# Head-masked copies of q: one GpSimd multiply replaced by four DMAs of the SyncE queue into a zeroed tile

## The chip, the cores and the metric

One core of a Trainium2 chip runs the whole kernel. The metric is the device time of the program in microseconds (us); the number to beat is the median of three runs. TensorE (PE), VectorE (DVE), ScalarE (ACT), GpSimd (POOL) and SyncE (SP) each run their own list of instructions in order and meet at semaphores. SP computes nothing here: it waits on semaphores and issues every DMA of the program.

## The reference, cut to what matters

For 16 batches: layer norm of x (224 rows of 512), 16-head cross attention against a context of 750 rows of 512, a residual, then a second layer norm and a gated feed-forward with block-wise FP4 quantization of activations and weights.

```python
qh = proj(layernorm(x), Wq, bq)         # 16 heads of 32
kh, vh = proj(ctx, Wk, bk), proj(ctx, Wv, bv)
scores = einsum('bhqd,bhkd->bhqk', qh, kh) / sqrt(32)
attn = softmax(scores, axis=-1)
x = x + einsum('bhqk,bhkd->bhqd', attn, vh) @ Wo.T + bo
x = x + ffn(layernorm(x))               # fp4 quantize/dequantize, silu(gate) * up, down
```

The softmax needs, for each head and each row of q, the maximum of its scores over the 750 keys. The change is about an operand of the matmuls that make these scores for the maximum.

## The kernel before, in words

The program has three stages: attention (about 0 to 1565 us), a short preparation of the feed-forward weights, and the feed-forward. The change is in attention alone.

**Tiling.** The 16 heads are 4 groups of 4 heads (`NG`, `HG`); a group fills the 128 partitions with 4 heads of 32 channels. For a group, q is a tile of 128 x 224 and k one of 128 x 750. Each fp32 operand is split into a high and a low part of the fp32r type, so a projection is 12 matmuls.

**Slots.** The work of a batch is four slots, one for each group g. A slot is a list of units sorted by a place between 0 and 12 (`slot_units`, L177; the places are in `PLACES` and `SLOT_PLACES`). Every engine walks the same sorted list and does its own share of each unit. In slot g the kernel makes the final scores and exponentials of group g, the maxima of group g+1 (units `max`, 16 of them, beginning at place 0.15), and the projections k and q of group g+2 (unit `q` between places 6.0 and 7.4). Twelve `score` units stand at places 0 to 11. Group numbers run on into the next batch. A slot takes some 19 to 28 us; four slots are the body of a hardware loop over batches 1 to 14, with the first and the last batch written out around it.

**The masked q.** A `max` unit multiplies one head of q with the k of all four heads in the group, over all 128 partitions at once. So q must be zero outside the 32 partitions of that head. The tile `q_masked` (two buffers, by the parity of the group) holds four such copies side by side, 128 x 4 x 224. Unit `mask_q` (place of `q` plus 0.05) makes it: on POOL, one multiply (L721) of q's high part, repeated four times, by a 0/1 tile `head_mask`. It waits until ACT has written q (L548) and until the last `max` unit that read this buffer is done. PE waits for it (`reached(pe, masked, ...)`, L468) ahead of the first of the 16 `max` matmuls of that group (L470), which stand at the start of the next slot. DVE reduces each result (L611).

**The queue of SP.** In order of place, a slot on SP is: `stack_low` (4 DMAs, L797, place 0.1), a load of a share of feed-forward weights (L773), `stack` (20 DMAs, L803 and L806, place 0.12), which copy k and q of the next group into the stacked operands of the final scores; in slot 0 then `load_ctx` (1500 KB, L780) and `load_x` (448 KB, L784) for the next batch, both at place 2.6; in slot 1 two stores of x1 (L790); in slot 3 a load of x (L787, place 6.6); and at place 11.6 of slots 0, 1 and 3 a store of quantized weights (L777), which waits for DVE. The last batch has no `load_ctx` and no `load_x`. All DMAs go through one hardware queue of SP.

Of the kernel before, what the change touches and what calls it, by code (L numbers as in the profile page):

```python
# [12 lines left out]
F32 = mybir.dt.float32  # L13
# [6 lines left out]
P = 128  # L20
# [235 lines left out]
def attention(nc, ctx, dram, ident, ln_consts, x1, ffn_raw, ffn_quant, batches):  # L256
# [4 lines left out]
    def sb(name, shape, dt=F32):  # L261
        return ctx.enter_context(nc.sbuf_tensor(name, shape, dt))
# [10 lines left out]
    ctx_hi = sb("ctx_hi", [P, KC, SKP], F32R)  # L273
    ctx_lo = sb("ctx_lo", [P, KC, SKP], F32R)
    ones = sb("ones", [P, DK])
    head_mask = sb("head_mask", [P, HG])
    biases = sb("biases", [P, 3, KC])
    bo_rows = sb("bo_rows", [QH, D])
    ctx_raw = sb("ctx_raw", [P, KC, SK])
# [57 lines left out]
    stacked = [sem(f"stacked{i}") for i in range(2)]  # L337
    low_stacked = sem("low_stacked")
    neg_zeroed = sem("neg_max_zeroed")
    head_mask_made = sem("head_mask_made")  # L340
    masked = sem("q_masked")
    fw_loaded = sem("fw_share_loaded")
    small_loaded = sem("small_loaded")
    w_loaded = [sem(f"w_loaded{n}") for n in range(4)]
# [24 lines left out]
    def stack_count(b, t):  # L369

        return (b * (NG // 2) + t // 2 + 1) * 16 * STACK_DMAS

    def low_count(b, t):

# [24 lines left out]
    def _(pe):  # L399
        def body(b, units, proj_last, max_last):  # L400
            proj = mx = 0
            for u in units:
# [46 lines left out]
                elif kind == "xt":  # L449
                    reached(pe, xn_done, 2 * (b + t) + u[2] + 1)  # L450
                    for c in range(KC):
                        last = nc.tensor.transpose(out[:, c * QH:(c + 1) * QH], xn[:, u[2], c * P:(c + 1) * P],
                                                   ident[0:QH, 0:QH])
                    last.then_inc(made["xt"], 1)
                elif kind == "out":
                    reached(pe, lo_done["sum"], count(b, "sum", NG * t + 3))
                    n = 0
                    for g in range(NG):
                        for os_, ws in PASSES:
                            last = nc.tensor.matmul(out[0:QH, :], o_part[os_][:, g, u[2] * QH:(u[2] + 1) * QH],  # L460
                                                    w_hi_lo[W_O][ws][:, g, :], start=(n == 0), stop=(n == 11))
                            n += 1
                    last.then_inc(made["out"], 1)
                elif kind == "max":
                    half, j, kh = u[2] // 8, u[2] % 8 // 2, u[2] % 2
                    if u[2] == 0:
                        reached(pe, hi_done["k"], count(b, "k", t, 1))
                        reached(pe, masked, count(b, "q", t))  # L468
                    lo, hi = KSPLIT[kh], KSPLIT[kh + 1]
                    nc.tensor.matmul(out[0:QH, 0:hi - lo], q_masked[t % 2][:, j, half * QH:(half + 1) * QH],  # L470
                                     k_part[t % 2][0][:, lo:hi], start=True, stop=True).then_inc(made["max"], 1)
                elif kind == "shift":
                    reached(pe, max_negated, count(b, "shift", t, u[2]))
                    nc.tensor.transpose(out[:, 0:QH], neg_max[:, u[2], :],
                                        ident[0:QH, 0:QH]).then_inc(made["shift"], 1)
                elif kind == "score":
                    p, j = u[2], u[3]
                    if p == 0 and j == 0:
                        reached(pe, stacked[t % 2], stack_count(b, t))
                        reached(pe, low_stacked, low_count(b, t))  # L480
                        reached(pe, shift_copied, count(b, "shift", t, 1))
                    reached(pe, exp_done, count(b, "score", t, p, j) - 2)
                    for k in range(2):
                        kt = 2 * p + k
                        last = nc.tensor.matmul(score_bank[j % 2][:, k * SQ:(k + 1) * SQ],  # L485
                                                kstack[t % 2][0:STK, j, kt * KW:kt * KW + P],
                                                qstack[t % 2][:, j, :], start=True, stop=True)
                    last.then_inc(made["score"], 1)
                elif kind == "pv":
                    p = u[2]  # L490
                    reached(pe, exp_done, count(b, "score", t, p, HG - 1))
                    if p == 0:
                        reached(pe, normalized, count(b, "sum", t - 2))
                        if t % 2 == 0:
                            reached(pe, v_copied, count(b, "v", 0, t // 2, KT - 1))
                    for k in range(2):
                        kt = 2 * p + k
                        for j in range(HG):
                            col = (t % 2) * P + j * DK
                            last = nc.tensor.matmul(pv_bank[t % 2][j * DK:(j + 1) * DK, 0:SQ],  # L500
                                                    values[:, t % NG // 2, kt, col:col + DK],
                                                    probs[p][:, j, k, :], start=(kt == 0), stop=(kt == KT - 1),
                                                    skip_group_check=True)

                        for j in range(HG):
                            last = nc.tensor.matmul(pv_bank[t % 2][j * DK:(j + 1) * DK, SQ:2 * SQ], ones[0:KW, :],  # L506
                                                    probs[p][:, j, k, :], start=False, stop=(kt == KT - 1),
                                                    skip_group_check=True)
                    last.then_inc(made["pv"], 1)
                elif kind == "need_w":  # L510
                    pe.wait_ge(w_lo_done, t + 1)
# [84 lines left out]
    def _(dve):  # L596
# [93 lines left out]
                    nc.vector.tensor_tensor(w_hi_lo[t][1][:, :, :], w_raw[t],  # L690
                                            w_hi_lo[t][0][:, :, :].bitcast(F32), ALU.subtract).then_inc(w_lo_done, 1)

        nc.vector.memset(head_mask[:, :], 0.0).then_inc(head_mask_made, 1)
        dve.wait_ge(head_mask_made, 1)
        for j in range(HG):
            nc.vector.memset(head_mask[j * DK:(j + 1) * DK, j:j + 1], 1.0).then_inc(head_mask_made, 1)
        nc.vector.memset(neg_max[:, :, :], 0.0).then_inc(neg_zeroed, 1)
        nc.vector.memset(ones[:, :], 1.0).then_inc(consts_made, 1)
        nc.vector.memset(ln_consts[:, 0:1], -0.5).then_inc(consts_made, 1)
# [6 lines left out]
    def _(pool):  # L706
        def body(b, units, proj_last, max_last):
            for u in units:
                kind, t = u[0], u[1]
                if kind == "norm":  # L710
                    n = 2 * (b + t) + u[2]
                    pool.wait_ge(var_done, n + 1)
                    nc.gpsimd.tensor_tensor(rstd[:, u[2]:u[2] + 1], mean_var[:, u[2], 1:2], ln_consts[0:QH, 1:2],
                                            ALU.add).then_inc(pow_steps, 1)
                    pool.wait_ge(pow_steps, 2 * n + 1)
                    nc.gpsimd.tensor_tensor(rstd[:, u[2]:u[2] + 1], rstd[:, u[2]:u[2] + 1], ln_consts[0:QH, 0:1],
                                            ALU.pow).then_inc(pow_steps, 1)
                elif kind == "mask_q":
                    pool.wait_ge(hi_done["q"], count(b, "q", t))
                    reached(pool, made["max"], count(b, "max", t - 2, 15))  # L720
                    nc.gpsimd.tensor_tensor(q_masked[t % 2][:, :, :],  # L721
                                            q_part[t % 2][0][:, :].unsqueeze(1).to_broadcast([P, HG, SQ]),
                                            head_mask[:, :].unsqueeze(2).to_broadcast([P, HG, SQ]), ALU.mult)\
                        .then_inc(masked, 1)
                elif kind == "add_bias":
                    reached(pool, res_loaded, 16 * (b + t + 1))
                    for h in range(2):
                        nc.gpsimd.tensor_tensor(res[:, h, :], res[:, h, :], bo_rows[:, :], ALU.add)\
                            .then_inc(bias_added, 1)

        nc.gpsimd.memset(ident[:, :], 0.0).then_inc(ident_made, 1)
        for par in range(2):
            nc.gpsimd.memset(kstack[par][0:SHIFT, :, SK:SKP].bitcast(F32), 0.0).then_inc(pads_zeroed, 1)
        for part in ctx_part:
            nc.gpsimd.memset(part[:, :, SK:SKP].bitcast(F32), 0.0).then_inc(pads_zeroed, 1)
        pool.wait_ge(ident_made, 1)
# [1 line left out]
                                base=0, pattern=[[-1, P]], channel_multiplier=1).then_inc(ident_made, 1)  # L738
        pool.wait_ge(consts_made, 3)
        pool.wait_ge(small_loaded, 64)  # L740
        pool.wait_ge(head_mask_made, 1 + HG)
        phases(pool, body)

    @block.sync
    def _(sp):
# [13 lines left out]
        def body(b, units, proj_last, max_last):  # L759
            for u in units:  # L760
# [27 lines left out]
                elif kind == "out":  # L788
                    reached(sp, x1_done, count(b, *u))
                    sp.dma_start(rows(x1, b + t, u[2]), res[:, u[2], :]).then_inc(x1_stored, 16)  # L790
                elif kind == "stack_low":

                    par = t % 2
# [5 lines left out]
                elif kind == "stack":  # L799
                    par = t % 2  # L800
                    for j in range(HG):
# [3 lines left out]
                        for r, qp in enumerate((0, 1, 0)):  # L805
                            sp.dma_start(qstack[par][heads_of[r], j, :].bitcast(F32),  # L806
                                         q_part[par][qp][heads_of[j], :].bitcast(F32)).then_inc(stacked[par], 16)

        phases(sp, body)
        sp.wait_ge(x1_stored, 32 * batches)  # L810
        sp.wait_ge(fw_stored, 48 * batches)
# [472 lines left out]
```

## Time and profile before

| what | value |
|---|---|
| median of 3 runs | 2342.99 us (2341.8 to 2348.76) |
| profiled execution, its own time | 2341.8 us |
| its span, first to last instruction | 2339.8 us |
| mean granted TensorE clock | 0.986 of full |
| PE busy | 2206.3 us, 94% of the span |
| DVE busy | 1802.4 us, 77% |
| ACT busy | 845.3 us, 36% |
| POOL busy | 199.9 us, 9% |
| POOL multiply into q_masked, L721 | 64 times, 107.6 us |
| DMA, 16 engines | 84 GB/s over the span |

The profile is of one execution. Busy time is the union of an engine's instructions. What a wait costs is read from the idle time ahead of an instruction and from what ended it, and only on the engine that bounds the stretch.

### The profile page before, as it was taken

The numbers are of one execution on the slowest core, as the hardware profiler recorded it, in microseconds if no ns is written. First come the engines' busy times: TensorE is split into PE (matmuls) and PEld (weight loads), VectorE is DVE, ScalarE is ACT, GpSimd is POOL, SyncE is SP. The second block draws the span as 40 slices with busy tenths as digits, with TensorE's granted clock in tenths as the row PEclk, the third lists the DMA queues.
The fourth block names the chain that finished last, engine by engine and source line by source line (L and its number), as shares of the span: only waits on it lengthen the run. The fifth ranks groups of instructions, "written<-read, shape, count | busy, mean of one in ns | idle before, by whom it ended". The sixth has DMA issues, their size and how long they took to land. (4 is left out here: it accounts for less than half of the span.)

```text
span 2339.8 us, 50409 instructions
## 1 busy us (share of the span) xinstructions
PE 2206.3 (94%) x17444; PEld 1866.8 (80%) x17444; DVE 1802.4 (77%) x3107; ACT 845.3 (36%) x1677; POOL 199.9 (9%) x226
## 2 busy tenths in 40 slices
PE   5999999999999999999999999975999999999998
PEld 4888788887888888888888788853788888888886
DVE  5767777777677776777767777747999999999986
ACT  4544444454444444444445444433111111111111
POOL 1110111110101101111110110100000000000000
PEclk9999999999999999999999999987999999999999
DMA  5343434434344344343443434325010100100100
GB/s 161 100 119 87 120 84 118 121 81 125 94 108 123 80 124 111 91 116 88 114 121 90 120 85 119 88 75 159 17 38 27 38 29 27 40 27 27 36 18 27
DMA packets 124001, 197.38 MB, mean 84 GB/s; under 512 B 29776, under 2 KB 72272, under 8 KB 121280
## 3 DMA queue, kind: packets, MB, share of 16 engines
q1 hardware_dynamic: 123840, 194.86, 30.0%
q8 instruction: 146, 2.39, 0.5%
q14 instruction: 15, 0.12, 0.0%
HBM read 75.67 MB, written 23.33 MB: 42 GB/s over the span
## 5 line engine op out<-in xcount | busy, mean ns | idle before, releaser
L611 DVE TENSOR_REDUCE row_max<-max_bank 112x1 f32<-112x376 f32 (+1 forms) x1024 | 523.0, 541 | 347.8 <-PE max_bank L470 342.8
L536 ACT ACTIVATE probs<-score_bank 125x448 f32<-125x448 f32 x768 | 404.7, 543 | 319.5 <-PE score_bank L485 311.7
L470 PE MATMUL max_bank<-k_high,q_masked 128*112 128x376 f32 (+1 forms) x1024 | 313.0, 353 | 17.1 <-DVE row_max L611 12.8
L485 PE MATMUL score_bank<-qstack,kstack 100*128 100x224 f32 x1536 | 301.7, 281 | 27.6 <-issue 23.7
L485 PEld LDWEIGHTS score_bank<-qstack,kstack 100*128 100x128 f32 x1536 | 262.6, 190 | 59.6 <-issue 51.6
L1145 ACT ACTIVATE f_act_gate<-gate_bank 128x512 f32<-128x512 f32 (+1 forms) x84 | 47.3, 563 | 516.4 <-PE up_bank L1100 516.4
L500 PE MATMUL pv_bank<-probs,values 125*32 125x224 f32 x3072 | 225.1, 366 | 9.2 <-ACT probs L536 9.2
L1100 PE MATMUL gate_bank<-ffn_gate_hi,f_xqt 128*128 128x512 f32 (+1 forms) x672 | 218.9, 387 | 8.1 <-DVE f_xqt L1206 8.1
L444 PE MATMUL proj_bank<-wv_hi,ctx_hi 128*128 128x256 f32 x768 | 221.2, 288 | 4.3 <-DVE wo_lo L690 4.3
L506 PE MATMUL pv_bank<-probs,ones 125*32 125x224 f32 x3072 | 219.4, 358 | 0.0
L444 PE MATMUL proj_bank<-wv_hi,ctx_lo 128*128 128x256 f32 x768 | 216.6, 282 | 0.0
L444 PE MATMUL proj_bank<-wv_lo,ctx_hi 128*128 128x256 f32 x768 | 216.0, 281 | 0.0
L1124 PE MATMUL down_bank<-ffn_down_hi,f_hqt 128*128 128x512 f32 x616 | 206.2, 401 | 6.6 <-DVE f_hqt L1222 6.6
L1100 PE MATMUL up_bank<-ffn_up_hi,f_xqt 128*128 128x512 f32 (+1 forms) x672 | 212.3, 377 | 0.0
L470 PEld LDWEIGHTS max_bank<-k_high,q_masked 128*112 128x112 f32 x1024 | 161.0, 177 | 62.0 <-issue 30.6
L721 POOL TENSOR_TENSOR q_masked<-q_part,head_mask 128x896 fp32r<-128x896 f32 x64 | 107.6, 1681 | 1106.3 <-ACT q_part L548 1106.3
L424 PE MATMUL proj_bank<-ctx_hi,wk_hi 128*128 128x376 f32 (+1 forms) x512 | 173.7, 339 | 17.8 <-DVE ctx_lo L645 17.8
L544 ACT ACTIVATE k_high<-proj_bank,biases 128x376 fp32r<-128x376 f32 (+1 forms) x128 | 73.6, 575 | 274.6 <-PE proj_bank L424 274.6
L424 PE MATMUL proj_bank<-ctx_lo,wk_hi 128*128 128x376 f32 (+1 forms) x512 | 171.6, 335 | 0.0
L424 PE MATMUL proj_bank<-ctx_hi,wk_lo 128*128 128x376 f32 (+1 forms) x512 | 171.3, 335 | 0.0
L444 PEld LDWEIGHTS proj_bank<-wv_hi,ctx_hi 128*128 128x128 f32 x768 | 146.5, 191 | 4.7 <-DVE wo_lo L690 4.6
L1100 PEld LDWEIGHTS gate_bank<-ffn_gate_hi,f_xqt 128*128 128x128 f32 x672 | 126.2, 189 | 27.9 <-DVE f_xqt L1206 8.5
(121 smaller groups left out, 4166.1 us busy)
## 6 DMA issues: line engine op xcount, KB each, us to landing
kstack<-k_high SPq DMA_DIRECT2D x512, 93.8 KB, 2.2
ctx_raw<-in_ctx SPq DMA_DIRECT2D x16, 1500.0 KB, 6.9
kstack<-k_low SPq DMA_DIRECT2D x256, 93.8 KB, 2.2
qstack<-q_part SPq DMA_DIRECT2D x768, 28.0 KB, 1.9
ffn_quant<-fw_share SPq DMA_DIRECT2D x48, 176.0 KB, 1.9
fw_raw<-ffn_quant SPq DMA_DIRECT2D x33, 256.0 KB, 4.1
xn<-in_x SPq DMA_DIRECT2D x16, 448.0 KB, 7.9
res<-in_x SPq DMA_DIRECT2D x16, 448.0 KB, 4.0
```

Source lines behind the costliest of these rows:

```text
L424: last = nc.tensor.matmul(out[:, 0:hi - lo], w_hi_lo[W_K][ws][:, c, g * P:(g + 1) * P], ctx_part[cs][:, c, lo:hi], start=(n == 0), stop=(n ...
L444: last = nc.tensor.matmul(out[:, 0:256], ctx_part[cs][:, c, kt * KW:kt * KW + P], w_hi_lo[W_V][ws][:, c, half * 256:(half + 1) * 256], sta ...
L470: nc.tensor.matmul(out[0:QH, 0:hi - lo], q_masked[t % 2][:, j, half * QH:(half + 1) * QH], k_part[t % 2][0][:, lo:hi], start=True, stop=Tr ...
L485: last = nc.tensor.matmul(score_bank[j % 2][:, k * SQ:(k + 1) * SQ], kstack[t % 2][0:STK, j, kt * KW:kt * KW + P], qstack[t % 2][:, j, :], ...
L500: last = nc.tensor.matmul(pv_bank[t % 2][j * DK:(j + 1) * DK, 0:SQ], values[:, t % NG // 2, kt, col:col + DK], probs[p][:, j, k, :], start ...
L506: last = nc.tensor.matmul(pv_bank[t % 2][j * DK:(j + 1) * DK, SQ:2 * SQ], ones[0:KW, :], probs[p][:, j, k, :], start=False, stop=(kt == KT ...
L536: nc.scalar.activation(probs[p][:, j, :, :], score_bank[j % 2][0:KW, 0:2 * SQ].rearrange("p (k q) -> p k q", k=2), ACT.Exp, scale=float(DK ...
L544: nc.scalar.activation(k_part[t % 2][0][:, lo:hi], src[:, 0:hi - lo], ACT.Identity, bias=biases[:, 1, t % NG:t % NG + 1]).then_inc(hi_done ...
L611: nc.vector.tensor_reduce(row_max[:, half, j, kh:kh + 1], mbank[0:QH, 0:KSPLIT[kh + 1] - KSPLIT[kh]], AX.X, ALU.max).then_inc(max_reduced, 1)
L721: nc.gpsimd.tensor_tensor(q_masked[t % 2][:, :, :], q_part[t % 2][0][:, :].unsqueeze(1).to_broadcast([P, HG, SQ]), head_mask[:, :].unsquee ...
L1100: last = nc.tensor.matmul(banks[par][:, 0:w], xqt[n % 2][xs_][:, kc, :], ffn[m][ws][:, kc, chunk(c)], start=(k == 0), stop=(k == 11))
L1124: last = nc.tensor.matmul(down_bank[n % 2][:, :], hqt[hs][:, m, :], ffn[2][ws][:, m, :], start=(m == 0 and k == 0), stop=(m == FC - 1 and ...
```

## The change

`mask_q` moves from POOL to SP. Both buffers of `q_masked` are set to zero once, by POOL, at the start. From then on, for each group SP issues four DMAs from SBUF to SBUF, each of 32 partitions x 224 (28 KB): head j's 32 partitions of q's high part go into copy j. The rest of the tile stays zero. The place in the unit list is unchanged. The waits are the same two, now made by SP. SP waits for the two memsets ahead of its first DMA. PE waits on a semaphore for each buffer, counted by 16 for each DMA. The tile `head_mask`, its five DVE memsets and the POOL multiply are gone.

```diff
@@ attention
-    head_mask = sb("head_mask", [P, HG])
...
-    head_mask_made = sem("head_mask_made")
-    masked = sem("q_masked")
+    mask_zeroed = sem("q_mask_zeroed")
+    masked = [sem(f"q_masked{i}") for i in range(2)]
...
+    def mask_count(b, t):
+
+        return (b * (NG // 2) + t // 2 + 1) * 16 * HG
...
@@ tensor, unit "max"
-                        reached(pe, masked, count(b, "q", t))
+                        reached(pe, masked[t % 2], mask_count(b, t))
@@ vector, start
-        nc.vector.memset(head_mask[:, :], 0.0).then_inc(head_mask_made, 1)
-        dve.wait_ge(head_mask_made, 1)
-        for j in range(HG):
-            nc.vector.memset(head_mask[j * DK:(j + 1) * DK, j:j + 1], 1.0).then_inc(head_mask_made, 1)
@@ gpsimd, body
-                elif kind == "mask_q":
-                    pool.wait_ge(hi_done["q"], count(b, "q", t))
-                    reached(pool, made["max"], count(b, "max", t - 2, 15))
-                    nc.gpsimd.tensor_tensor(q_masked[t % 2][:, :, :],
-                                            q_part[t % 2][0][:, :].unsqueeze(1).to_broadcast([P, HG, SQ]),
-                                            head_mask[:, :].unsqueeze(2).to_broadcast([P, HG, SQ]), ALU.mult)\
-                        .then_inc(masked, 1)
@@ gpsimd, start, between the memsets of kstack and of ctx_hi, ctx_lo
+        for par in range(2):
+            nc.gpsimd.memset(q_masked[par][:, :, :].bitcast(F32), 0.0).then_inc(mask_zeroed, 1)
...
-        pool.wait_ge(head_mask_made, 1 + HG)
@@ sync, body, between "out" and "stack_low"
+                elif kind == "mask_q":
+                    sp.wait_ge(hi_done["q"], count(b, "q", t))
+                    reached(sp, made["max"], count(b, "max", t - 2, 15))
+                    for j in range(HG):
+                        sp.dma_start(q_masked[t % 2][heads_of[j], j, :].bitcast(F32),
+                                     q_part[t % 2][0][heads_of[j], :].bitcast(F32)).then_inc(masked[t % 2], 16)
@@ sync, ahead of the first unit
+        sp.wait_ge(mask_zeroed, 2)
         phases(sp, body)
```

The order on SP in slot 0 of the loop, before: the end of the stack, the two loads for the next batch, the store of weights and the next slot's first DMAs. `ctx_raw` is the context of the next batch, `xn` its x.

```order
L803 DMA kstack<-k_high 32x750 x2
L806 DMA qstack<-q_part 32x224 x3
L52 ISA
L780 ISA
L780 DMA ctx_raw<-in_ctx 128x3000
L52 REGISTER_ALU
L784 ISA
L784 DMA xn<-in_x 112x2x512
L776 ISA
L777 DMA ffn_quant<-fw_share 128x352
```

The same place with the change (line numbers are those of the changed kernel):

```order
L802 DMA kstack<-k_high 32x750 x2
L805 DMA qstack<-q_part 32x224 x3
L52 ISA
L773 ISA
L773 DMA ctx_raw<-in_ctx 128x3000
L52 REGISTER_ALU
L777 ISA
L777 DMA xn<-in_x 112x2x512
L785 REGISTER_ALU
L52 ISA
L788 DMA q_masked<-q_part 32x224 x4
L769 ISA
```

The four mask DMAs stand behind the two large loads and ahead of the store of weights. In slots 1, 2 and 3 they stand behind the stack (in slot 1 behind the two stores of x1, in slot 3 ahead of the load of x).

The start of SP's list with the change, with the semaphores that each instruction waits for:

```order
L777 DMA xn<-in_x 112x2x512 [waits q_mask_zeroed]
L758 DMA values<-in_wk 128x2048
L762 DMA biases<-in_bq 128x4
L762 DMA biases<-in_bk 128x4
L762 DMA biases<-in_bv 128x4
L763 DMA bo_rows<-in_bo 112x512
L773 DMA ctx_raw<-in_ctx 128x3000
L758 DMA probs<-in_wq 128x2048
L758 DMA probs<-in_wv 128x2048
L758 DMA values<-in_wo 128x2048 [waits w_lo_done]
L788 DMA q_masked<-q_part 32x224 [waits q_hi_done]
L788 DMA q_masked<-q_part 32x224 x3
```

The first DMA of the program now has a wait, and the first mask stands ahead of the first stack.

## Rows read from the trace of the kernel before

**Rows 1.** Window, us; busy (x) of PE, PEld, DVE, ACT, POOL; clock, DMA, GB/s.
```profile
100.00:1540.00 1440.00, 1391.11 (x13191) 1184.63 (x13187) 1059.51 (x2243) 666.74 (x1359) 163.38 (x146) 0.99 0.40 105
```
**Rows 2.** The mask on POOL: its group on the page.
```profile
L721 POOL TENSOR_TENSOR q_masked<-q_part,head_mask 128x896 fp32r<-128x896 f32 x64 | 107.6, 1681 | 1106.3 <-ACT q_part L548 1106.3
```
**Rows 3.** SP, slot 0 of a loop pass: start, time to issue, DMA.
```profile
640.01 0.36 SPq L780 DMA_DIRECT2D ctx_raw<-in_ctx  x1
640.63 0.35 SPq L784 DMA_DIRECT2D xn<-in_x  x1
645.85 0.36 SPq L777 DMA_DIRECT2D ffn_quant<-fw_share  x1
```
**Rows 4.** PE, first max matmul of slot 1 of the same pass.
```profile
646.25 0.51 PE L470 MATMUL max_bank<-k_high,q_masked 128*112 128x376 f32 x2
```
**Rows 5.** Those DMAs (issued 640 to 641, and 645.8): size, us to landing.
```profile
xn<-in_x SPq DMA_DIRECT2D x1, 448.0 KB, 8.2
...
ffn_quant<-fw_share SPq DMA_DIRECT2D x1, 176.0 KB, 3.7
```
**Rows 6.** The pass with the latest landing: issue, landing, first max matmul.
```profile
832.24 0.35 SPq L784 DMA_DIRECT2D xn<-in_x  x1
...
xn<-in_x SPq DMA_DIRECT2D x1, 448.0 KB, 10.3
...
835.55 0.51 PE L470 MATMUL max_bank<-k_high,q_masked 128*112 128x376 f32 x2
```
**Rows 7.** The pass with the least delay: issue, landing, first max matmul.
```profile
1022.93 0.35 SPq L784 DMA_DIRECT2D xn<-in_x  x1
...
xn<-in_x SPq DMA_DIRECT2D x1, 448.0 KB, 7.2
...
1028.46 0.51 PE L470 MATMUL max_bank<-k_high,q_masked 128*112 128x376 f32 x2
```
**Rows 8.** Landings: two loads of the start, and two kinds over the whole run.
```profile
values<-in_wk SPq DMA_DIRECT2D x1, 1024.0 KB, 5.6
biases<-in_bq SPq DMA_DIRECT2D x1, 2.0 KB, 5.2
...
qstack<-q_part SPq DMA_DIRECT2D x768, 28.0 KB, 1.9
ffn_quant<-fw_share SPq DMA_DIRECT2D x48, 176.0 KB, 1.9
```
**Rows 9.** Slot 2: SP's last stack DMAs, and PE's first max of slot 3.
```profile
686.89 1.86 SPq L806 DMA_DIRECT2D qstack<-q_part  x3
...
696.08 0.51 PE L470 MATMUL max_bank<-k_high,q_masked 128*112 128x376 f32 x2
```
**Rows 10.** PE at the start: the first masked matmul, and its wait of 4.32 us.
```profile
29.80 0.40 PE L470 MATMUL max_bank<-k_high,q_masked 128*112 128x376 f32 x1 [2.39 <-POOL q_masked L721]
...
43.06 0.58 PE L444 MATMUL proj_bank<-wv_hi,ctx_hi 128*128 128x256 f32 x1 [4.32 <-DVE wo_lo L690]
```
**Rows 11.** Granted clock behind PE's idle time, three stretches (columns as Rows 1).
```profile
43.06:45.79 2.73, 2.73 (x12) 2.73 (x13) 0.00 (x0) 0.00 (x0) 0.00 (x0) 0.50 0.35 84
527.90:531.30 3.40, 3.38 (x43) 2.41 (x44) 1.44 (x3) 0.77 (x2) 0.00 (x0) 1.00 0.45 117
622.90:626.30 3.40, 3.40 (x32) 1.90 (x35) 1.00 (x2) 0.54 (x1) 0.00 (x0) 0.50 0.40 89
```
**Rows 12.** DVE's L844 (ns min/median/max), and PE's wait L474 in 100 to 1540.
```profile
L844 DVE TENSOR_SCALAR fw_power<-fw_power x48: 329/333/1058, 72.2 to 1553.1; 128x352 f32<-128x352 f32 x48
...
PE max_bank L474 <- DVE neg_max L616: 3.8, 14, 0.3
```
**Rows 13.** The start on POOL and SP.
```profile
0.74 0.20 POOL L731 MEMSET ident<- 128x128 f32 x1 [0.29 <-POOLq L1259]
0.88 0.16 POOL L733 MEMSET kstack<- 96x16 f32 x2
...
0.74 0.39 SPq L784 DMA_DIRECT2D xn<-in_x  x1
```

## The prediction

> **What bounds the kernel now.** I read the busy time by engine first, then the group of the edited instruction, then SP's timeline beside PE's at the place where the masked tile is first used, and last the landing times of the DMAs. In the attention stage PE is busy 1391.1 of 1440 us [rows 1], so it idles 49 us there in all; DVE is busy 1060 us and POOL 163 us of the same stretch. PE sets the time, and a microsecond that PE loses is a microsecond of the program, because there is almost no idle time in which to catch up. The mask on POOL costs 1.68 us a time, 64 times, and its idle time ahead of it ends with ACT's write of q [rows 2]: it starts as soon as q is there. PE waited for it once in the whole run, 2.39 us at 29.80 us [rows 10]. So the removed work stood beside the bound. The question is whether the new DMAs land before PE comes to them.
>
> **What is removed.** 107.6 us of POOL and five DVE memsets in the first microsecond, none of it waited for but the one time at the start. It has one side effect. The weight quantization on DVE, L844, takes 0.33 us in the median and up to 1.06 us [rows 12]; a slow one lies beside a POOL multiply; 16 of its 48 instances do, one a batch, and 16 of L846 in the same way. Without the multiply DVE gets back some 0.7 us twice a batch. What PE can have of that: the 14 waits of L474 for DVE, 3.8 us in all [rows 12], which come some 3 us behind the slow L844. I take 3.8 us as gain; the ends are 0 and about 11 us (the other waits of PE for DVE in the stage, which stand 8 us behind the slow L846, with DVE idle in between).
>
> **What is added, at the start.** SP waits for two POOL memsets of 896 columns. The 128-column memset lets the next one start after 0.14 us, and two of 16 columns took 0.16 us together [rows 13]; that makes about 0.00085 us a column and 0.8 us a memset (an estimate from these rows), 1.6 us for both, ending near 2.6 us. SP's first DMA moves from 0.74 to about 2.65: +1.9 us. Every first load hangs on it and PE's first matmul on them, so all of it counts. The ends are 1.0 and 3.7 us (each memset as slow as the multiply, 1.68 us). Then the first mask: SP issues such a copy in 0.62 us (three in 1.86, [rows 9]) and it lands 1.9 us behind its issue [rows 8]. Four take 4 x 0.62 + about 1.3 = 3.8 us from q where POOL took 1.8, so PE's first max comes 2.0 us later. DVE was busy until 32.0 us with another operation and could not have reduced it earlier, so I carry 1.1 us of it to the wait at 43.06 [rows 10]; the ends are 0 and 2.
>
> **What is added, in slots 1, 2 and 3.** Four DMAs occupy SP for 2.5 us and land 1.3 us after that. In slot 2 SP's last stack DMA ends at 688.75 and PE first reads the tile at 696.08 [rows 9]: 7.3 us of room for 3.8. Over all passes the room in these three slots is 6.1 to 10.5 us, less 1 to 2 us for the stores of x1 in slot 1. They are hidden. What is queued behind them on SP is a load of x (needed in the next batch), a store that waits for DVE anyway, and the next slot's stack. SP idles 4 us and more ahead of that, so nothing moves.
>
> **What is added, in slot 0.** This is the term that decides. The mask DMAs stand right behind the loads of the next context and x. In the pass of [rows 3] these are issued at 640.01 and 640.63, so the masks could be issued from 641.0, end at 643.5, and by their own 1.9 us land at 644.8, ahead of PE's first max at 646.25 [rows 4]. But they are in the same queue as 1948 KB. x took 8.2 us to land, at 648.8; the store of weights, issued at 645.85, took 3.7 us and landed at 649.5 [rows 5]. In the median of the whole run such a store takes 1.9 us [rows 8]. The clearest row is from the start: the 2 KB of a bias took 5.2 us because it was issued behind 1024 KB [rows 8]. In this queue a small transfer lands behind the large one ahead of it. So the masks land after x, and PE, which reads them at place 0.15 of slot 1, waits.
>
> The Trainium skill would qualify this: "DMA: Bandwidth & Descriptors", in its section on DMA queues, says that descriptors of a ring are consumed in ring order but that completion is not first in, first out for the issuing engine, since a DMA may be spread over fewer than 16 engines. By that a mask DMA could finish earlier than x if it used engines that are done sooner; by the bias row even 2 KB did not. That case is the first rival below.
>
> The delay by pass is the landing of x less the start of the first max. In this pass it is 2.6 us; the largest is 832.24 + 10.3 - 835.55 = 7.0 [rows 6], the smallest 1022.93 + 7.2 - 1028.46 = 1.7 [rows 7]. Read in the same way for the passes of batches 1 to 14: 6.1, 1.9, 3.5, 1.8, 3.8, 2.6, 3.2, 7.0, 5.9, 1.7, 3.8, 3.8, 3.9, 4.4, sum 53.4 us. In batch 0 x lands 8 us ahead of the need (69.0 against 77.4), and the last batch has no loads: 14 waits. The masks land a little behind x: the store behind it landed 0.1 to 1.7 us later; the masks have 112 KB and are queued at once, so I take 0.5 us, and 0.1 us until PE starts. 14 x 0.6 = 8.4. Together 61.8 us, by ends of 54 and 78.
>
> Can PE make it up? Behind the waiting matmul stand all others of slot 1. DVE had no backlog there: it started its reduction 0.37 us behind PE's matmul, after an idle time. So only where DVE itself waited for x in the old order does something come back; I take 1.5 us for all passes.
>
> **The clock.** A PE that idles may restart at half clock. After the wait of 4.32 us the granted clock was 0.50 for 2.7 us of work; of the 14 loop ends with about 1.5 to 2.0 us of idle time, five went this way (622.9) and nine did not (527.9) [rows 10, 11]. In this trace no idle time of PE above 3 us was without such a stretch. 11 of the 14 waits would be above 3 us with the 0.6 added, three near 2.4. Such a stretch takes 2.7 to 3.4 us and loses half of it, 1.3 to 1.7 us. I take 12 x 1.5 = 18 us; the ends are 0 and 28.
>
> **The sum**, on the profiled execution's own 2341.8 us: + 1.9 + 1.1 + 61.8 - 1.5 - 3.8 + 18 = 2419.3. The median of the runs shown is 1.2 us above that execution, less than anything here resolves. I predict 2419 us, 3.2% slower. With the waits but no loss of clock it is 2401, with the low ends of the other terms too, 2385; with the high ends of all 2453.
>
> **Rivals.**
> - The masks are not held up by the loads (the rings let a 28 KB transfer finish early, in about 4 us from 641.0). Then only start and relief remain: 2341.8 + 3.0 - 3.8 = 2341, and with the full relief of 11 us on DVE 2334. This is the case on the other side: its place is L474 and L470's waits for DVE, its price 0.5 us and less a batch, and it decides if the masks land by 646.2. Against it stand the bias row and the store; for it, that no 28 KB copy in the trace was ever issued right behind these loads. 0.10, of which a third would be measurably faster.
> - The masks land late, but PE's loss is partly taken back, by fewer loop-end stalls or DVE waits, or the clock stays up: 2380 to 2402. What speaks for it is the nine loop ends without a loss; against it, that PE has just 49 us of idle time to give, half of it at the loop's end where a branch is the reason. 0.18.
> - The masks are late in more places: the issue itself is slowed while the loads are under way (issues of SP behind them are already a little slower), or the masks land 2 us and more behind x, so each pass loses 2 us more, and slot 1 with its stores is late too. 14 x 2 = 28 us more: about 2447. 0.10.
> - The forecast: 0.62, for 2402 to 2440.
>
> **Numbers.** A measurement of this kernel can tell about 0.3% (7 us) from no change. Faster 0.04, within 0.3% 0.06, slower 0.90. The range leaves out the first rival and half of the third: 2382 to 2440.
>
> **What would show it.** In the profile after, PE has about 14 waits at the first max matmul of slot 1, ended by a DMA into q_masked, 2.3 to 7.6 us each; nearly none in slots 0, 2 and 3. The landing median of the mask DMAs is near 2 us, and its maximum 7 to 10 us. L844 is never above 0.4 us in attention. PE's first matmul comes near 19.7 us instead of 17.84. Mean granted clock falls below 0.986. The prediction is wrong if the masks behind the loads land within 4 us of their issue, or if PE's time in slots 1 shrinks by what it waited.

## The result, and the profile after

The changed kernel took 2423.5 us in the median of 4 runs (2416.3 to 2426.8), the kernel before 2343.8 us (2341.8 to 2348.8). The ratio is 1.0333 with a 95% interval of 1.0301 to 1.0364: 3.3% slower, against a forecast of 2419 us. The direction, the place and the wait are as forecast: PE waits in slot 1 for masks that are late behind the loads. Why they are late was told too simply (experiment 2), and the total is near the forecast partly by luck, since two terms of the sum were off in opposite ways: the waits for the masks were 11 us shorter, the loss by TensorE's clock 16 us larger.

The profiled execution took 2425.1 us. Lines of its page:

```profile
span 2423.2 us, 50583 instructions
## 1 busy us (share of the span) xinstructions
PE 2240.0 (92%) x17444; PEld 1885.2 (78%) x17444; DVE 1764.5 (73%) x3102; ACT 844.4 (35%) x1677; POOL 92.0 (4%) x164
...
L473 PE MATMUL max_bank<-k_high,q_masked 128*112 128x376 f32 (+1 forms) x1024 | 321.1, 361 | 68.3 <-DMA q_masked<-q_part 55.4
...
xn<-in_x SPq DMA_DIRECT2D x16, 448.0 KB, 8.0
q_masked<-q_part SPq DMA_DIRECT2D x256, 28.0 KB, 1.9
```

POOL lost the 107.6 us of [rows 2], and that bought PE 3.8 us at most. The span grew by 83.4 us. PE is busy 33.7 us more with the same 17,444 matmuls, and idle 183.2 us instead of 133.5 (span less busy time), 49.7 more. The matmuls that read the mask have 68.3 us of idle time ahead of them, 55.4 of it ended by a mask DMA. The median landing of the mask DMAs, 1.9 us, gives no hint; the maximum does. The summary of the tile q_masked (instructions, then landing as min/median/max):

```profile
L788 SPq DMA_DIRECT2D q_masked<-q_part x256: 507/591/1585, 30.4 to 1604.6; - x128
L727 POOL MEMSET q_masked<- x2: 841/841/841, 1.0 to 1.7; 128x896 f32 x2
...
DMA to landing us min/median/max: 1.7/1.9/8.4
```

The pass of batch 6 in the changed kernel, the one that [rows 3 to 5] show before. SP's issues, then the landings, then PE:

```profile
670.58 0.34 SPq L773 DMA_DIRECT2D ctx_raw<-in_ctx  x1
671.18 0.35 SPq L777 DMA_DIRECT2D xn<-in_x  x1
671.73 2.56 SPq L788 DMA_DIRECT2D q_masked<-q_part  x4
676.75 0.36 SPq L770 DMA_DIRECT2D ffn_quant<-fw_share  x1
...
xn<-in_x SPq DMA_DIRECT2D x1, 448.0 KB, 8.0
q_masked<-q_part SPq DMA_DIRECT2D x2, 28.0 KB, 6.7
...
679.97 0.66 PE L473 MATMUL max_bank<-k_high,q_masked 128*112 128x376 f32 x1 [2.46 <-DMA q_masked<-q_part]
```

The masks were issued from 0.55 us behind x on and took 6.7 us (median of the two issued within the asked stretch; the last of the four, by itself, 6.2) where such a copy takes 1.9. x landed at 679.2, the last mask at 679.9, PE started at 679.97 after 2.46 us of idle time. The four masks of a group count up one semaphore, so only the landing of the last is certain; it is also the one that PE waits for. What that did to the clock, in four stretches (window, then busy time of PE, PEld, DVE, ACT, POOL; then the granted clock):

```profile
675.00:677.50 2.50, 2.50 (x39) 1.50 (x37) 1.67 (x4) 1.83 (x4) 0.00 (x0) 1.00 0.96 307
677.51:679.97 2.46, 0.00 (x0) 0.00 (x0) 0.00 (x0) 0.54 (x1) 0.00 (x0) 0.88 0.90 243
679.97:686.20 6.23, 6.23 (x41) 4.00 (x42) 2.33 (x6) 0.00 (x0) 0.04 (x1) 0.50 0.43 110
686.20:690.00 3.80, 3.80 (x23) 3.34 (x22) 2.04 (x6) 1.44 (x3) 1.25 (x4) 1.00 0.40 99
```

The clock was full (2.4 GHz) before the wait, half (1.2 GHz) for the 6.2 us behind it, then full again. The wait of 2.46 us cost 2.46 + 6.23 / 2 = 5.6 us (an estimate: at half clock the same matmuls take twice as long). The second part is what the forecast made too small.

### The profile page after: what moved, and what is told of

It reads as the page before. It is cut to its first block and busy times, and to the rows that moved or that the text cites. A ratio compares the mean times of both kernels' runs of the same rounds, so it can differ in the third digit from the quotient of the medians.

```text
span 2423.2 us, 50583 instructions
## 1 busy us (share of the span) xinstructions
PE 2240.0 (92%) x17444; PEld 1885.2 (78%) x17444; DVE 1764.5 (73%) x3102; ACT 844.4 (35%) x1677; POOL 92.0 (4%) x164
## 3 DMA queue, kind: packets, MB, share of 16 engines
q8 instruction: 146, 2.39, 0.4%
## 5 line engine op out<-in xcount | busy, mean ns | idle before, releaser
L473 PE MATMUL max_bank<-k_high,q_masked 128*112 128x376 f32 (+1 forms) x1024 | 321.1, 361 | 68.3 <-DMA q_masked<-q_part 55.4
L503 PE MATMUL pv_bank<-probs,values 125*32 125x224 f32 x3072 | 234.9, 379 | 9.2 <-ACT probs L539 9.2
L509 PE MATMUL pv_bank<-probs,ones 125*32 125x224 f32 x3072 | 232.5, 376 | 0.0
L427 PE MATMUL proj_bank<-ctx_hi,wk_hi 128*128 128x376 f32 (+1 forms) x512 | 176.2, 344 | 20.5 <-DVE ctx_lo L648 20.5
L1100 PEld LDWEIGHTS gate_bank<-ffn_gate_hi,f_xqt 128*128 128x128 f32 x672 | 126.3, 189 | 27.9 <-DVE f_xqt L1206 8.5
L509 PEld LDWEIGHTS pv_bank<-probs,ones 125*32 125x32 f32 x3072 | 105.3, 116 | 53.5 <-issue 12.0
```

The lines of the kernel that those rows point to most:

```text
L427: last = nc.tensor.matmul(out[:, 0:hi - lo], w_hi_lo[W_K][ws][:, c, g * P:(g + 1) * P], ctx_part[cs][:, c, lo:hi], start=(n == 0), stop=(n ...
L1100: last = nc.tensor.matmul(banks[par][:, 0:w], xqt[n % 2][xs_][:, kc, :], ffn[m][ws][:, kc, chunk(c)], start=(k == 0), stop=(k == 11))
```

## The experiments

Each line of a profile named below is of the run's own profiled execution. PE's idle time is span less busy time.

**1. Loads ahead of the weight share and the stack in slot 0 (e1_loads_first).** On the changed kernel:

```diff
-        add((at["load"],) * 2, ("load_ctx", 1), ("load_x", 1))
+        add((0.105, 0.106), ("load_ctx", 1), ("load_x", 1))
```

> The changed kernel with one edit: the loads of the next batch's context and x stand ahead of the stack in slot 0, not behind it, so the masks have 15 us of stack copies between them and the loads. Theory (queue order: the masks wait behind 1948 KB of the same queue): the waits of PE for q_masked in slot 1, 51 us in the changed kernel, fall to under 3 us, the landing maximum of the mask DMAs falls from 8.4 us to under 4, and the time is the kernel before plus the start (2.7 us), less up to 4 us that DVE gives back: 2340 to 2350 us. Rival (the 256 extra DMAs cost by themselves, in SP's issue time or in engine share, wherever the loads stand): PE still loses, 2390 us or more. Second rival (the stack, now queued behind the loads, is late and PE waits for it or for k_low instead): PE has new waits at the scores or at k_lo, 2360 to 2400.

Measured: 2434.8 us, ratio 1.0383 (1.0362 to 1.0404). Theory and second rival missed. The time fits the first rival's number (2390 or more), but not its reason: PE's new waits are for DVE. The waits (engine, line, what it waited for: us, times, longest) and one landing:

```profile
DVE fw_amax L834 <- DMA fw_share<-in_gate: 81.7, 15, 7.2
PE max_bank L473 <- DVE row_max L614: 71.5, 35, 5.7
...
fw_share<-in_gate SPq DMA_DIRECT2D x16, 176.0 KB, 8.7
```

The wait for the masks in slot 1 is gone, as the theory says: 0.33 us in all, where it was 51 in the changed kernel. But the load of the weight share, which stands at place 0.11, had come to stand behind the two large loads. It landed in 8.7 us instead of the 2.4 of the changed kernel, DVE waited 81.7 us for it instead of 3.6, and PE 71.5 us for DVE instead of 11.3. The loads now struck the next small transfer behind them, a place where I had not looked for it.

**2. The masks on another queue (e2_other_queue).** GpSimd issues the four DMAs, at the same place of the list; the loads stay. A one-column multiply ahead of them takes the waits. SP's wait for the zeroed tiles at the start goes too, and PE's first matmul is back at 18.3 us instead of 20.5.

```diff
+                elif kind == "mask_q":
+                    pool.wait_ge(hi_done["q"], count(b, "q", t))
+                    reached(pool, made["max"], count(b, "max", t - 2, 15))
...
+                    for j in range(HG):
+                        nc.gpsimd.dma_start(q_masked[t % 2][j * DK:(j + 1) * DK, j, :].bitcast(F32),
+                                      q_part[t % 2][0][j * DK:(j + 1) * DK, :].bitcast(F32)).then_inc(masked[t % 2], 16)
```

> The changed kernel, but GpSimd issues the four mask DMAs of each group, on its own queue, at the same place in the unit list; the loads stay where they are. SP no longer waits for the zeroed masks at the start. Theory (order within one queue): on another queue the masks of slot 0 don't stand behind the loads. They share the same DMA engines with them, so they land in 2 to 5 us from their issue, and PE's waits in slot 1 fall below 15 us in all: 2345 to 2365 us. Rival (what delays the masks is the bytes in flight on the engines, not the order of a queue): the masks still land after x, 7 us and more behind their issue, PE waits 40 us and more, 2400 or more.

Measured: 2395.2 us, ratio 1.0217 (1.0184 to 1.0249), between the two theories and outside both. Issues and landings of one pass, and PE behind them:

```profile
657.85 0.37 SPq L784 DMA_DIRECT2D ctx_raw<-in_ctx  x1
658.16 2.18 POOL L725 DMA_DIRECT2D q_masked<-q_part  x4 [0.27 <-issue]
658.48 0.35 SPq L788 DMA_DIRECT2D xn<-in_x  x1
...
ctx_raw<-in_ctx SPq DMA_DIRECT2D x1, 1500.0 KB, 7.4
xn<-in_x SPq DMA_DIRECT2D x1, 448.0 KB, 8.6
q_masked<-q_part POOLq DMA_DIRECT2D x4, 28.0 KB, 5.9
...
665.88 0.60 PE L475 MATMUL max_bank<-k_high,q_masked 128*112 128x376 f32 x2 [2.33 <-DMA q_masked<-q_part]
```

In this pass the last mask is there at 665.8, ahead of x (667.1), and it is so in 11 of the 14 passes, where in the changed kernel it never is. But the masks still take 5.9 us (median of the four) against the 1.7 when nothing large is under way. PE's waits in slot 1 fell from 51 to 33 us, 1.2 us a pass.

Most of that is not the queue's order but a side effect of the edit. GpSimd has no loads to issue first, so its last mask goes out 1.4 us behind x (median of the 14 passes) instead of 2.5. From issue to landing it takes 6.1 us, in the changed kernel 6.3. In three passes GpSimd issued it as late behind x as SP does (2.1 to 2.6 us); there it landed 0.2 to 0.3 us behind x, against 0.7 to 0.9 in the changed kernel. So the order within one queue, which the prediction named as the cause, is worth about 0.5 us here. A small copy issued beside 1948 KB of other traffic is slow on either queue. The Trainium skill ("DMA: Bandwidth & Descriptors", on DMA queues) says that an engine takes turns between its queues, a packet at a time. The trace agrees in so far as the masks on their own queue landed a little sooner but paid for the sharing: 5.9 us against 1.7.

**3. The wait filled with matmuls (e3_filled).** On the changed kernel, ahead of PE's wait for the mask:

```diff
+                        if t % NG == 2:
+                            for _ in range(20):
+                                nc.tensor.matmul(out[0:QH, 0:376], k_part[t % 2][0][:, 0:QH],
+                                                 k_part[t % 2][0][:, 0:376], start=True, stop=True)
                         reached(pe, masked[t % 2], mask_count(b, t))
```

> The changed kernel with 20 matmuls of 376 columns added on PE ahead of its wait for the mask in slot 1 of every batch; they write a max bank that the real matmul overwrites. 20 x 0.17 = 3.4 us of work, which fills the wait where there is one and is added where it is shorter. By the waits of the changed kernel the idle time left would be 12 us of 51, and the work that sticks out 15 us. Theory (a good part of the loss is TensorE's clock after the idle time, 34 us of added busy time): the stretches at half clock behind the waits go, the mean granted clock rises from 0.969 to 0.98 or more, and the time is 2423 + 15 - 25 = 2413 us or less. Rival (the clock has nothing to do with these waits): clock stays at 0.97, time 2435 to 2440.

Measured: 2424.0 us, ratio 1.0329 (1.0312 to 1.0346). The same time as the changed kernel, with 320 more matmuls:

```profile
PE 2273.6 (94%) x17764; PEld 1929.7 (80%) x17764; DVE 1761.8 (73%) x3102; ACT 845.3 (35%) x1677; POOL 90.4 (4%) x164
...
L473 PE MATMUL max_bank<-k_high 128*112 128x376 f32 x320 | 57.2, 333 | 0.0
```

The added matmuls took 57.2 us. Without them PE would be busy 2216.4 us, 23.6 less than in the changed kernel, for the same work; the granted clock rose from 0.969 to 0.980. The theory asked for 25 us back and the rival for none. Of the stretches at half clock behind the waits for a mask, 12 in the changed kernel, three are left; those behind the loop's end are eight in both. The total, 2424, lies between the theory (2413 or less) and the rival (2435 or more). Of the 11 us above the theory, nearly 7 are work that sticks out: the added matmuls took 57.2 us instead of 54.4, and PE's idle time fell by 35.4 (183.2 to 147.8) instead of 39. The clock gave back 1.4 us less than asked, and the rest is between the profiled executions and the medians.

**4. The DMAs beside the old mask (e4_dmas_beside).** The kernel before, with the four DMAs at the same places of SP's queue, into tiles `q_copy` that nobody reads.

```diff
+                elif kind == "mask_q":
+                    sp.wait_ge(hi_done["q"], count(b, "q", t))
+                    reached(sp, copied[t % 2], mask_count(b, t - 2))
+                    for j in range(HG):
+                        sp.dma_start(copies[t % 2][heads_of[j], j, :].bitcast(F32),
+                                     q_part[t % 2][0][heads_of[j], :].bitcast(F32)).then_inc(copied[t % 2], 16)
```

> The kernel before, mask on GpSimd and all, and beside it the four DMAs per group at the same places of SP's queue, into tiles that nothing reads and PE doesn't wait for. Theory (the loss is PE's wait for the masks behind the loads, and nothing else of the DMAs): the time stays within 3 us of the kernel before, 2341 to 2348 us. Rival (issue time on SP, or DMA traffic, cost PE something): 2355 or more.

Measured: 2347.7 us, ratio 1.0012 (0.9999 to 1.0025); 3.4 us above the kernel before in the same runs, where I had said 3 and the interval just includes none. The DMAs are late here too, only nobody waits:

```profile
L801 SPq DMA_DIRECT2D q_copy<-q_part x256: 507/590/1687, 27.7 to 1522.1; - x128
...
DMA to landing us min/median/max: 1.7/1.9/7.4
```

With the same 256 DMAs and the same late landings, but without the wait on PE, 80 us become at most 6. Issue time on SP and traffic by themselves are not the cause; the wait is.

**5. Loads between the weight share and the stack (e5_loads_mid).** The repair that the first experiment pointed to, and the wait for the zeroed tiles moved:

```diff
-        add((at["load"],) * 2, ("load_ctx", 1), ("load_x", 1))
+        add((0.115, 0.116), ("load_ctx", 1), ("load_x", 1))
...
                 elif kind == "mask_q":
+                    if isinstance(b, int) and b == 0 and t < 2:
+                        sp.wait_ge(mask_zeroed, 2)
                     sp.wait_ge(hi_done["q"], count(b, "q", t))
...
-        sp.wait_ge(mask_zeroed, 2)
         phases(sp, body)
```

> The changed kernel with two edits: in slot 0 the two loads stand behind the load of the weight share and ahead of the stack (in e1 they stood ahead of both, and DVE waited 81.7 us for the weight share behind them); and SP waits for the zeroed masks ahead of the first mask, not ahead of its first load. Theory (all of the loss is queue order: masks behind loads, and in e1 the weight share behind them): PE waits for a mask only at the start, DVE's wait for the share is back to about 5 us, the clock back to 0.98, PE's first matmul at 18 us, and the time 2341 to 2348 us, the same as before. Rival (the stack or k_low, queued behind the loads now, becomes late): new PE or DVE waits, 2360 us or more.

Measured: 2351.8 us, ratio 1.0030 (1.0018 to 1.0041). The waits and the landing:

```profile
PE max_bank L473 <- DMA q_masked<-q_part: 7.8, 3, 4.4
...
DVE fw_amax L835 <- DMA fw_share<-in_gate: 2.6, 2, 1.7
...
DMA to landing us min/median/max: 1.7/1.8/3.3
```

Moving two DMAs by a few places in SP's list, with the late wait that experiment 7 takes by itself, brought back all but 6 of the 80 us. The masks are now issued 14 us behind the loads and land in 1.8 us. The 0.3% that is left is 4 us more than I had allowed. The trace has the start's wait (4.4 us instead of 2.4), 3.5 us of waits in slot 1 of two batches, and 8.9 us more busy time of PE; against the waits stand the 3.8 us that DVE gave back, so the idle time is up by 1.3 us only.

**6. No mask at all after the first two groups (e6_mask_free).** The kernel before; later groups use the two tiles of the first batch again, and PE's wait for them goes too. This kernel leaves the mask out, so its maxima are of an old q.

```diff
-                elif kind == "mask_q":
+                elif kind == "mask_q" and t < 2 and isinstance(b, int) and b == 0:
                     pool.wait_ge(hi_done["q"], count(b, "q", t))
```

> The kernel before, but the mask is made only for the first two groups of the first batch; all later groups use these two tiles again, so the maxima are of an old q. No mask work on any engine after that. It bounds what the change could have won at best. Theory (the mask on GpSimd stood beside the bound and cost only DVE's slowed quantization, of which PE sees 3.8 us): 2338 to 2343 us. Rival (the shared access of GpSimd and DVE cost more, up to 11 us): 2330 to 2335.

Measured: 2340.8 us against 2346.2 in the same runs, ratio 0.9982 (0.9969 to 0.9995). The whole prize of taking the mask off GpSimd was about 0.2% (0.05 to 0.31), near the theory's 3.8 us. A way of making the mask that costs nothing could have won about this.

**7. The late wait for the zeroed tiles alone (e7_late_zero).** The second edit of experiment 5 on the changed kernel.

> The changed kernel with one edit: SP waits for the zeroed masks ahead of the first mask and not ahead of its first load. Theory: SP's first load goes out at 0.75 us again, PE's first matmul moves from 20.5 back to 18 us, and the rest is as in the changed kernel: 2.7 us less, 2420 us by the median. Rival (the start's loads are bound by something else): first matmul still at 20 us.

Measured: 2417.5 us, ratio 1.0298 (1.0273 to 1.0323). PE's first matmul started at 18.2 us instead of 20.5. The time is 6 us below the changed kernel's median, where 2.7 was forecast, but the two were timed apart and their intervals overlap; only the 2.4 us at the start are shown.

**8. Loads behind the masks (e8_loads_last).** On the changed kernel:

```diff
-        add((at["load"],) * 2, ("load_ctx", 1), ("load_x", 1))
+        add((7.18, 7.19), ("load_ctx", 1), ("load_x", 1))
```

> The changed kernel with one edit: the two loads stand behind the masks of slot 0, so the masks have nothing large ahead of them and x and the context are issued some 3 us later. Theory of order: PE's waits for masks in slot 1 go (under 3 us in all), but x lands near 6 us behind the start of slot 1 and DVE, which reads it at place 1.3, waits 2 to 4 us for it in each of 14 batches, and PE behind DVE part of that: 2360 to 2385 us. Rival (DVE has room for it): 2345 to 2352.

Measured: 2392.5 us, ratio 1.0190 (1.0160 to 1.0219), 8 us above the theory's range. Its waits:

```profile
DVE stats L669 <- DMA xn<-in_x: 66.6, 15, 6.6
...
PE max_bank L473 <- DVE row_max L614: 35.1, 41, 2.8
...
PE max_bank L473 <- DMA q_masked<-q_part: 6.7, 3, 4.4
```

The masks are in time (2.3 us of waits in slot 1), and now x is late: DVE waited 66.6 us for it, in the changed kernel not at all (14.5 in the kernel before), and PE 35.1 for DVE instead of 11.3. The 1948 KB can't be put right behind the masks either; of the three new places tried, only the one of experiment 5, ahead of the stack and behind the weight share, costs almost nothing.

**9 and 10. A late mask without any mask DMA (e9_late_mask_4, e10_late_mask_6).** The kernel before; in slot 0 GpSimd makes N more multiplies ahead of the real one, in a chain of waits (N is 4, in the other 6):

```diff
+                    if t % NG == 2:
+                        for n in range(4):
+                            reached(pool, spun, (b + t // NG) * 4 + n)
+                            nc.gpsimd.tensor_tensor(spin[:, :, :], ..., ALU.mult).then_inc(spun, 1)
+                        reached(pool, spun, (b + t // NG + 1) * 4)
                     nc.gpsimd.tensor_tensor(q_masked[t % 2][:, :, :],
```

> The kernel before, mask on GpSimd and no mask DMAs, but in slot 0 GpSimd makes four more multiplies of the same kind into an idle tile ahead of the real one, so the mask is late at the start of slot 1 in all 16 batches, by 5 x 1.75 + 0.1 - 6.4 = 2.4 to 2.8 us by its usual room of 6.2 to 6.4 us. No DMA is changed. Theory (a wait of TensorE costs its length and in part a stretch at half clock, whatever made it wait): 16 x 2.6 = 42 us of waits, and 8 to 20 us more busy time of TensorE with a granted clock below 0.984: 2394 to 2406 us. Rival (the wait costs only its length): 2384 to 2388, busy time unchanged.

> The same with six more multiplies: the mask is late by 7 x 1.75 + 0.1 - 6.4 = 5.9 to 6.3 us in all 16 batches, 97 us of waits. Theory: every wait has a stretch at half clock behind it, 25 to 40 us more busy time of TensorE, clock near 0.965, time 2465 to 2480. Rival (length alone): 2440.

Measured: 2407.5 us, ratio 1.0250 (1.0230 to 1.0269), and 2492.1 us, ratio 1.0615 (1.0596 to 1.0634). Lines of the page and waits, with four and then with six:

```profile
span 2406.6 us, 50529 instructions
...
PE 2234.0 (93%) x17444; PEld 1879.7 (78%) x17444; DVE 1868.9 (78%) x3107; ACT 845.1 (35%) x1677; POOL 312.0 (13%) x290
...
PE max_bank L476 <- DVE neg_max L618: 28.1, 17, 1.7
PE max_bank L472 <- POOL q_masked L731: 22.0, 17, 2.4
```
```profile
span 2490.3 us, 50603 instructions
...
PE 2259.3 (91%) x17444; PEld 1894.1 (76%) x17444; DVE 1919.6 (77%) x3107; ACT 844.3 (34%) x1677; POOL 368.2 (15%) x322
...
PE max_bank L472 <- POOL q_masked L731: 79.9, 17, 5.4
```

The waits for the mask came out shorter than I had worked out (19.6 and 77.5 us in slot 1 instead of 42 and 97), but PE also waited 28 us for its maxima (L476) where it had waited 5, with DVE slowed by the added multiplies (busy 1868.9 us instead of 1802.4). The times are 1.5 and 12 us above the theory's ranges, and the busy time with four and with six is above the 8 to 20 and 25 to 40 us that it allowed. The rival is out: with four, PE's idle time is up by 39.1 us and its busy time by 27.7 for the same matmuls; with six, by 97.5 and 53.0. No DMA was touched. So the lost clock follows from PE's waiting, whatever it waits for. With four, no single idle time of PE between 60 and 1600 us was above 2.1 us.

**11. The loads' new place in the kernel before (e11_before_loads_mid).** The first edit of experiment 5, without the change.

> The kernel before with the two loads of slot 0 moved ahead of the stack, behind the load of the weight share, as in e5: mask on GpSimd. Theory (in the kernel before nothing of PE waited behind the loads, and only DVE waited 14.5 us for x, hardly seen by PE): no change, within 4 us of the kernel before. Rival (the loads' place costs by itself, and explains e5's 0.3%): 2349 to 2353. Second rival (it gains, because x is there earlier): 2338 to 2341.

Measured: 2345.5 us, ratio 0.9995 (0.9983 to 1.0006). The place of the loads costs and gains nothing while nobody small and urgent stands behind them. What is left in experiment 5 comes with the masks. No version that was run with the masks by DMA beats the kernel before.

## Why the prediction was right, and where it was off

- **What bounds.** PE, as read from [rows 1]. The 6.7 us a batch of freed GpSimd time (4 x 1.68) changed the time by nothing that the sum didn't hold already; experiment 6 bounds it at 0.2%.
- **Slots 0, 2 and 3.** No wait for a mask, but for the one at the start. Right.
- **Slot 1.** 14 waits in batches 1 to 14, 0.9 to 6.8 us each, ended by the mask DMAs; the masks landed 0.7 to 0.9 us behind x, where I took 0.5. The wait is right: experiments 1, 5 and 8 move it by moving the loads, and 4 shows no loss where nobody waits. The reason given, that in one queue a small transfer lands behind the large one ahead of it, held for the last mask in all 14 passes, but the queue is not what makes it slow: on another one it still took 6.1 us instead of 6.3 (experiment 2). The size was off: 50.3 us in these 14, not 61.8, and four of them under the 2.3 us that I had as the least. I had compared x's landing with PE's arrival in the undisturbed pass. In the changed kernel eight of the passes had a stretch at half clock in slot 0, at or behind the loop's end. There PE came to the mask later (6.5 us behind the issue of x, against 4.1), and the waits were 2.2 us in the mean, against 5.4 in the six passes without. That this is the cause is read from the trace, no run tests it. A 15th wait of 0.8 us, in the last batch, which has no loads, I had not foreseen, nor is its cause settled.
- **The clock.** This is the term that failed: I took 18 us with ends of 0 and 28, and PE's busy time grew by 33.7. I had counted 12 stretches at half clock behind the 14 waits, and there were 12. What failed is their length, taken as 2.7 to 3.4 us from [rows 10, 11]: PE worked 55.8 us at half clock in them, 4.6 us each (6.2 in the pass above), and lost 27.9 where I took 18. Three more loop ends than before had a stretch, eight for five (5.1 us), and the longer first wait had one (1.7 us), which I had at nothing. The rule that idle times above 3 us count and shorter ones seldom do was wrong both ways: the waits of 1.48, 1.80, 1.86, 2.46 and 2.67 us had a stretch, and the one of 3.07 us had none. In experiment 9, 12 loop ends had one, with idle times no longer than before; why one has it and another not stays open. The work behind the wait of 1.86 us and behind the one of 3.07 us:

```profile
1389.33:1392.74 3.41, 3.41 (x34) 1.54 (x34) 1.00 (x2) 0.00 (x0) 0.00 (x0) 0.50 0.59 152
1490.10:1493.50 3.40, 3.40 (x41) 2.43 (x42) 1.77 (x4) 0.00 (x0) 0.00 (x0) 1.00 0.38 107
```

  PE between 60 us and the end of the stage, before and after:

```profile
60.00:1552.00 1492.00, 1438.71 (x13631) 1223.42 (x13630) 1094.57 (x2325) 690.35 (x1408) 170.72 (x154) 0.99 0.39 105
```
```profile
60.00:1636.00 1576.00, 1475.34 (x13658) 1243.98 (x13656) 1059.01 (x2332) 691.93 (x1413) 64.81 (x92) 0.97 0.39 104
```

  Of the stage's growth by 84 us, 36.6 are busy time. The records of the clock sum to 106 us at half clock in it, 24 before. The Trainium skill ("TensorE: Matmul & The Clock Gate", on oscillation) prices such time at its length times one half: 41 us for the 82 more, and the trace agrees with 36.6, since a part of that time was idle.
- **The start.** SP's first DMA went out at 2.62 us, where I had said 2.65, and the two memsets took 0.84 us each. PE's first matmul was 2.7 us later, not 1.9, and the first mask cost 4.36 us of waiting instead of 2.39, the 2.0 more that I had worked out. I took 3.0 for both. The first max of the second group was 5.3 us later (62.40 against 57.07); a stretch at half clock behind the 4.36 us, which I had not counted here, is in that.
- **The relief of DVE.** L844 takes at most 0.34 us now, and the 14 waits of L474 for DVE [rows 12] are gone: 3.8 us, as said.
- **The rivals.** That the masks would slip past the loads and land within 4 us was wrong on both queues: the last mask took 5.0 to 8.4 us on this one and 6.1 in the median on the other. That mask DMAs would be late in more places was wrong. That the loss is partly taken back was half right: waits got shorter, by the trace through PE's own slower clock. (The low end of the sum adds up to 2384, not 2385.)

## What to carry to other kernels

When work moves from an idle engine to DMAs, read what large transfer is under way at each place where they are issued, not the median landing: a 28 KB copy issued within 4 us behind 1948 KB took 5 to 8 us here, and another queue hardly helped; issued 14 us behind, it took 1.8. Look at the next small and urgent transfer in the same way when a large one is moved, since experiments 1 and 8 only moved the wait. And price a wait of TensorE above its length: with 39 to 98 us of added idle time, each microsecond came with another 0.5 to 0.7 us of slower matmuls (changed kernel 33.7 for 49.7, late masks 27.7 for 39.1 and 53.0 for 97.5); in experiments 2 and 8, with 26 to 30 us of it, with 0.8 and 0.9.

## What the runs showed of the hardware that was not expected

- Waits of TensorE of 1 to 2 us, repeated, cost clock too: in experiment 9 the granted clock fell to 0.974 from 0.986 without one idle time above 2.1 us between 60 and 1600 us.
- A transfer on another queue than a large load's is still slowed by it, from 1.7 to 5.9 us here, nearly as much as on the same queue: issued equally late behind the load, it landed 0.2 to 0.3 us behind it instead of 0.7 to 0.9.
- Which of several equal idle times of TensorE has a stretch at half clock behind it changes from kernel to kernel: 5, 8 and 12 loop ends in the kernel before, the changed kernel and experiment 9, all after 1.5 to 2.4 us.
